# The last attention of a four-layer kernel, from a loop over batches to an unrolled list of slots

## The diff under test

The bodies and loops are replaced by one list of slots that is unrolled on every engine. Slot i = 4b + g belongs to head group g of batch b. In its slot TensorE transposes the probabilities of unit i, makes the scores of unit i+2 and the products of unit i-1; the other work of neighbouring batches is dealt out over the four slots. Projections now run three batches ahead, and the one product for queries and keys of 512 columns is done as two of 256 columns in two slots. Query head rows are transposed in slot 2 for batch b+2, key head rows in slot 0 for batch b+1, both into bank 3. Scores alternate between banks 4 and 5, the output uses bank 0 in place of bank 7. `xn`, `q3_stack` and `k3_parts` get two buffers each and `v3_parts` three. Shapes and data types of the work are the same otherwise.

```diff
-S3_BANK = (4, 5, 3, 4)
-HEAD_ROW_BANK = (5, 3)
+L3_SLOTS = range(-13, UNITS + 4)
+S3_BANK = (4, 5)
...
-        xn = sb("xn", [128, KC, T])
+        xn = sb("xn", [128, 2, KC, T])
...
-        v3_parts = sb("v3_parts", [128, 2, 2, HEADS, V3], FP16)
+        v3_parts = sb("v3_parts", [128, 3, 2, HEADS, V3], FP16)
         q3_hi_part = sb("q3_hi_part", [128, GROUPS, T], FP16)
-        q3_stack = sb("q3_stack", [128, GROUPS, T], FP16)
-        k3_parts = sb("k3_parts", [128, 2, GROUPS, T], FP16)
+        q3_stack = k_rows[:, 0:4].rearrange("p (s c) n -> p s (c n)", s=2).rearrange("p s (g t) -> p s g t", t=T)
+        k3_parts = qk_rows[:].rearrange("p (s c) w n -> p s c (w n)", s=2).rearrange("p s c (g t) -> p s c g t", t=T)
...
-                def l3_project_qk(b):
-                    pe.wait_ge(xn_ready, b + 1)
-                    at_least(pe, qk_g_ready, b)
+                def l3_project(w, b):
+                    if w == 0:
+                        pe.wait_ge(xn_ready, b + 1)
+                        at_least(pe, qk_g_ready, b)
                     for k in range(KC):
-                        i = mm(bank[1][:], xn[:, k], w_qkv_sb[:, k, 0:2 * N], start=(k == 0), stop=(k == KC - 1), skip_group_check=True)
-                    i.then_inc(qkv3_ready, 1)
+                        i = mm(bank[1][:, w * N:(w + 1) * N], xn[:, b % 2, k], w_qkv_sb[:, k, w * N:(w + 1) * N], start=(w == 0 and k == 0), stop=(k == KC - 1), skip_group_check=True)
+                    if w == 1:
+                        i.then_inc(qkv3_ready, 1)
...
+                def l3_head_rows(w, b):
+                    if w == 0:
+                        pe.wait_ge(qk3_ready, b + 1)
+                        at_least(pe, k3_copied, b)
+                    else:
+                        pe.wait_ge(q3_copied, b + 1)
+                    for g in range(GROUPS):
+                        i = nc.tensor.transpose(bank[3][:, g * T:(g + 1) * T], qk_pad[:, w, 4 * g:4 * g + 4].rearrange("p h d -> p (h d)"), identity[:])
+                    i.then_inc(head_rows_transposed, 1)
...
+                for i in L3_SLOTS:
+                    b, g = divmod(i, GROUPS)
+                    if is_unit(i):
+                        l3_transposes(i)
+                    if is_unit(i + 2):
+                        l3_scores(i + 2)
+                    if is_unit(i - 1):
+                        l3_values(i - 1)
+                    if g == 0 and is_batch(b + 1):
+                        l3_head_rows(1, b + 1)
+                    if g < 2 and is_batch(b + 3):
+                        l3_project(g, b + 3)
+                    if g == 1 and is_batch(b - 1):
+                        l3_output_rows(b - 1)
+                    if g == 2 and is_batch(b + 2):
+                        l3_head_rows(0, b + 2)
+                    if g == 2 and is_batch(b - 1):
+                        l3_final(b - 1)
+                    if g == 3 and is_batch(b + 3):
+                        l3_project_v(b + 3)
...
+                for i in L3_SLOTS:
+                    b, g = divmod(i, GROUPS)
+                    if is_unit(i):
+                        l3_prob_highs(i)
+                    if g == 2 and is_batch(b - 1):
+                        l3_output_copy(b - 1)
+                    if is_unit(i + 1):
+                        l3_exponentials(i + 1)
+                    if g == 0 and is_batch(b + 2):
+                        l3_value_highs(b + 2)
+                    if g == 0 and is_batch(b + 1):
+                        l3_key_highs(b + 1)
+                    if g == 1 and is_batch(b + 3):
+                        l3_squares(b + 3)
+                    if g == 2 and is_batch(b + 2):
+                        l3_query_highs(b + 2)
+                    if g == 3 and is_batch(b + 4):
+                        l3_norm(b + 4)
...
+                for b in range(-3, B):
+                    if is_batch(b):
+                        l3_take_x3(b)
+                    if is_batch(b + 3):
+                        l3_head_norms(b + 3)
...
+                for i in L3_SLOTS:
+                    b, g = divmod(i, GROUPS)
+                    if is_unit(i + 2):
+                        l3_maxima(i + 2)
+                    if g == 0 and is_batch(b - 1):
+                        l3_row_sums(b - 1)
+                    if g == 3 and is_batch(b - 1):
+                        l3_out(b - 1)
+                    if is_unit(i):
+                        l3_prob_lows(i)
+                    if g == 0 and is_batch(b - 1):
+                        l3_outputs(b - 1)
+                    if g == 0 and is_batch(b + 2):
+                        l3_value_lows(b + 2)
+                    if g == 1 and is_batch(b + 1):
+                        l3_key_lows(b + 1)
+                    if g == 1 and is_batch(b + 2):
+                        l3_head_scale(b + 2)
+                    if g == 2 and is_batch(b + 3):
+                        l3_head_means(b + 3)
+                        l3_head_gain(b + 3)
+                    if g == 3 and is_batch(b + 2):
+                        l3_query_lows(b + 2)
```

More of the change, by code:

```diff
@@ L322, in at_least @@
                 engine.wait_ge(semaphore, value)
[L324 to L331, removed]
         def is_batch(b):
-            return not isinstance(b, int) or 0 <= b < B
+            return 0 <= b < B
         def unit_group(u):
@@ L641, in l3_project_v @@
                 def l3_project_v(b):
+                    at_least(pe, out_ready, b - 3)
                     at_least(pe, v3_copied, b)
                     for k in range(KC):
-                        i = mm(bank[0][:, 0:N], xn[:, k], w_qkv_sb[:, k, 2 * N:], start=(k == 0), stop=(k == KC - 1), skip_group_check=True)
+                        i = mm(bank[0][:, 0:N], xn[:, b % 2, k], w_qkv_sb[:, k, 2 * N:], start=(k == 0), stop=(k == KC - 1), skip_group_check=True)
                     i.then_inc(v3_projected, 1)
[L647 to L653, removed]
@@ L655, in l3_scores @@
-                def l3_scores(b, g):
-                    at_least(pe, probs3_ready, b * GROUPS + (1 if g == 3 else 0))
+                def l3_head_rows(w, b):
[7 more added lines that the diff above has]
+                    i.then_inc(head_rows_transposed, 1)
@@ L658, in l3_scores @@
+                def l3_scores(n):
+                    b, g = divmod(n, GROUPS)
+                    if g == 0:
+                        pe.wait_ge(k3_copied, b + 1)
+                    at_least(pe, probs3_ready, n - 1)
                     rows = slice(32 * g, 32 * g + 32)
@@ L660, in l3_scores, with l3_transposes @@
                         for part in range(2):
-                            i = mm(bank[S3_BANK[g]][:, j * T:(j + 1) * T], q3_stack[rows, j], k3_parts[rows, part, j], start=(j == 0 and part == 0), stop=(part == 1), skip_group_check=True)
+                            i = mm(bank[S3_BANK[g % 2]][:, j * T:(j + 1) * T], q3_stack[rows, b % 2, j], k3_parts[rows, b % 2, part, j], start=(j == 0 and part == 0), stop=(part == 1), skip_group_check=True)
                     i.then_inc(scores3_ready, 1)
-                def l3_transposes(b, g):
-                    pe.wait_ge(probs3_ready, b * GROUPS + g + 1)
-                    at_least(pe, probs3_t_lo_ready, b * GROUPS + g - 1)
+                def l3_transposes(n):
+                    g = n % GROUPS
+                    pe.wait_ge(probs3_ready, n + 1)
+                    at_least(pe, probs3_t_lo_ready, n - 1)
                     for j in range(4):
@@ L669, in l3_transposes, with l3_values @@
                     i.then_inc(transposed3_ready, 1)
-                def l3_values(b, p, g):
-                    pe.wait_ge(probs3_t_lo_ready, b * GROUPS + g + 1)
+                def l3_values(n):
+                    b, g = divmod(n, GROUPS)
+                    pe.wait_ge(probs3_t_lo_ready, n + 1)
                     if g == 0:
                         pe.wait_ge(v3_copied, b + 1)
-                        at_least(pe, out_ready, b)
+                        at_least(pe, o_ready, b)
                     for j in range(4):
@@ L679, in l3_values @@
                             for w in range(2):
-                                i = mm(bank[7][:, h * V3:(h + 1) * V3], probs3_t[:, g % 2, part, j], v3_parts[:, p, w, h], start=(h == 0 and part == 0 and w == 0), stop=(part == 1 and w == 1), skip_group_check=True)
+                                i = mm(bank[7][:, h * V3:(h + 1) * V3], probs3_t[:, g % 2, part, j], v3_parts[:, b % 3, w, h], start=(h == 0 and part == 0 and w == 0), stop=(part == 1 and w == 1), skip_group_check=True)
                     i.then_inc(outputs3_ready, 1)
@@ L684, in l3_output_rows @@
                     pe.wait_ge(o_ready, b + 1)
+                    pe.wait_ge(v3_copied, min(b + 4, B))
                     for k in range(KC):
-                        i = nc.tensor.transpose(bank[7][:, k * 128:(k + 1) * 128], o_sb[:, k * 128:(k + 1) * 128], identity[:])
```

(113 more changed lines are left out.)

22 lines of the change are left out of this document (removed).

## The computation

```python
xn = _rms_norm(x, g_norm) * (1.0 + scale) + shift      # scale, shift from the condition, per batch
q, k, v = (xn @ W_qkv) split into heads
q = _rms_norm(q, g_q); k = _rms_norm(k, g_k)
attn = softmax(einsum('bhqd,bhkd->bhqk', q, k) * d ** (-0.5))
o = einsum('bhqk,bhkd->bhqd', attn, v)                 # heads side by side again
out = x + o + o @ W_out
```

## Where the time went without the edit

| what | value |
|---|---|
| median of 3 runs | 1272.27 us (1268.02 to 1272.41) |
| the profiled execution: time, span | 1274.74 us, 1273.0 us |
| PE busy | 1058.7 us (83%) |
| DVE busy | 1009.0 us (79%) |
| ACT busy | 779.9 us (61%) |
| POOL busy | 454.2 us (36%) |
| first scores of the last attention (L661) | at 1043.76 us of the span |

### Its profile

One profiled execution on the slowest core, in us unless ns is written; L12 is line 12 of the kernel. 1 busy time (PEld: TensorE's weight loads), 2 busy tenths in 40 slices (PEclk: granted clock), 3 DMA queues, 4 the chain that ended last, 5 costly groups with the idle time before them and its releaser, 6 DMA issues.

```text
span 1273.0 us, 58404 instructions
## 1 busy us (share of the span) xinstructions
PE 1058.7 (83%) x20209; PEld 803.1 (63%) x20209; DVE 1009.0 (79%) x5919; ACT 779.9 (61%) x4134; POOL 454.2 (36%) x1232
## 2 busy tenths in 40 slices
PE   2998888887988888888888888888888779888887
PEld 1444444443457777777777777777777656666766
DVE  0768888785359999999999999999999447777674
ACT  1568788786246666666666666666666337776664
POOL 2446665653412323232323232323222134433440
PEclk9999999999875555555555555555555568888886
DMA  8000000000000000000000000000000000000000
GB/s 316 17 2 2 2 2 2 2 2 1 1 2 2 0 0 0 0 0 0 0 0 0 0 0 0 0 0 0 0 0 0 1 1 6 13 8 8 11 10 14
DMA packets 10854, 13.48 MB, mean 11 GB/s; under 512 B 6036, under 2 KB 8728, under 8 KB 10648
## 3 DMA queue, kind: packets, MB, share of 16 engines
q1 hardware_dynamic: 10792, 12.67, 2.9%
HBM read 10.57 MB, written 2.10 MB: 10 GB/s over the span
## 4 chain that ended last, share of the span: by engine, by line
DVE 43%; PE 33%; ACT 12%; issue 9%; POOL 1%; DMA 1%; SPq 1%; DVEq 0%; ACTq 0%; POOLq 0%
DVE bank L1184 16%; DVE stage_base L1184 6%; PE bank L460 6%; DVE tanh_lo L1215 5%; DVE cubic L1184 4%; PE bank L638 4%; PE bank L527 3%; DVE q_state L1184 3%; PE bank L439 3%; ACT bank L818 3%; PE bank L668 3%; DVE negmax L1128 3%; ACT tanh_hi L817 2%; ACT probs_t L753 2%; PE bank L661 2%
## 5 line engine op out<-in xcount | busy, mean ns | idle before, releaser
L544 PE MATMUL bank<-tanh_hi,coupling_parts 128*128 128x16 f16 x6144 | 250.4, 176 | 100.2 <-ACT tanh_hi L817 81.2
L544 PEld LDWEIGHTS bank<-tanh_hi,coupling_parts 128*128 128x128 bf16 x6144 | 203.9, 105 | 142.2 <-ACT tanh_hi L817 118.7
L817 ACT ACTIVATE tanh_hi<-bank 128x32 f16<-128x32 f32 x512 | 100.9, 197 | 246.1 <-DVE bank L1184 246.1
L1128 DVE TENSOR_REDUCE negmax<-bank 128x2 f32<-128x512 f32 x256 | 170.5, 688 | 66.2 <-PE bank L439 65.2
L558 PE MATMUL bank<-h_split,w_hh_parts 128*128 128x16 f16 x4608 | 205.6, 175 | 2.4 <-DVE h_split L1211 2.3
L558 PEld LDWEIGHTS bank<-h_split,w_hh_parts 128*128 128x128 bf16 x4608 | 177.6, 105 | 4.2 <-DVE h_split L1211 2.7
L1053 POOL TENSOR_TENSOR p_pairs<-p_terms 128x32 f32<-128x32 f32 x127 | 31.8, 251 | 399.9 <-ACT p_terms L829 399.9
L753 ACT ACTIVATE probs_t<-bank 128x512 f32<-128x512 f32 x256 | 149.0, 601 | 20.0 <-PE bank L444 19.1
L560 PE MATMUL bank<-h_split,w_hh 128*128 128x16 f16 x1536 | 154.1, 174 | 0.0
L1084 POOL TENSOR_TENSOR qk_rstd<-qk_mean,minus_half 128x32 f32<-128x32 f32 x16 | 86.8, 5427 | 127.5 <-DVE qk_mean L1349 127.5
L550 PE MATMUL bank<-tanh_lo,coupling 128*128 128x16 f16 x2048 | 130.7, 174 | 0.6
(11 more groups left out here) (168 smaller groups left out, 2800.6 us busy)
## 6 DMA issues: line engine op xcount, KB each, us to landing
mask_rows<-in_cond_rows_dram SPq DMA_DIRECT2D x4, 512.0 KB, 7.5
SEQ<-in_x_seq_dram SPq DMA_DIRECT2D x1, 2048.0 KB, 14.9
out_dram<-v_batch SPq DMA_DIRECT2D x16, 128.0 KB, 1.7
cand_all<-in_x_cbn_dram SPq DMA_DIRECT2D x3, 512.0 KB, 7.6
w_hh_sb<-in_w_hh_dram SPq DMA_DIRECT2D x1, 768.0 KB
w_ih_sb<-in_w_ih_dram SPq DMA_DIRECT2D x1, 768.0 KB
w_qkv_sb<-in_w_qkv_dram SPq DMA_DIRECT2D x1, 768.0 KB
cand_all<-in_x_cbn_dram SPq DMA_DIRECT2D x2, 256.0 KB, 4.0
```

Source lines behind the costliest of these rows:

```text
L544: mm(bank[s % 2][:, m * B:(m + 1) * B], coupling_parts[:, part, k, m * 128:(m + 1) * 128], tanh_hi[:, s % 2, k * B:(k + 1) * B], start=(pa ...
L817: activation(tanh_hi[:, s % 2], q_psum(s), ACT.Tanh).then_inc(tanh_hi_ready, 1)
L1128: nc.vector.tensor_reduce(negmax0[:, u % 2, :, j], bank[i % 3][:].rearrange("p (c k) -> p c k", c=KC), AXIS_X, ALU.max, negate=True).then_ ...
```

## On the chip

The edit saved 1.4% of the run time.

| | before | after |
|---|---|---|
| median | 1272.34 us (4 runs) | 1255.93 us (1248.69 to 1259.08, 4 runs) |
| ratio | 1 | 0.9862, 95% interval 0.9821 to 0.9903 |
| the profiled execution: time, span | 1274.74, 1273.0 us | 1259.08, 1257.3 us |
| last of the VectorE products before the last attention ends | 1026.9 us | 1035.4 us |
| from there to the end ("the stage") | 246.1 us | 221.9 us |

A forecast was written before the change was run, and what follows sets the result against it. TensorE's queue was taken to set the last attention's pace, with VectorE and ScalarE leaving little slack afterwards. 1272 - 25 (1.7 us over 15 batches) + 3 at the start = 1250 us, range 1236 to 1264.

The forecast's parts named there:

- The main cause: Last attention: most of TensorE's 1.6 us of waiting and of the half-clock projection's excess, 1.0 to 1.2 us a batch, goes.
- The projection: Query and key projection in the last attention: at full clock two halves take about 2.06 us or rather less, not 3.01.
- The batch: Last attention: 12.0 us a batch from 13.7, PE's work about 11, uneven VectorE and ScalarE slots adding; saves 25 us.
- The start: Start of the last attention: third projection before the first scores, first maxima queued behind a head scale; about 3 us lost.
- The sum: Whole kernel: 1272 us less 25 over 15 batches of the last attention, plus 3 at its start, giving 1250 us.
- The way to a slower kernel: Last attention: ScalarE's highs and exponentials stop TensorE every slot, half clock spreads, 0.5 us more a batch, 1283 us; slower 0.06.

## Review

### Why the prediction was right, and where it was off

Forecast: 1250 us (1236 to 1264), from a batch of 12.0 us in place of 13.7 and 3 us lost at the start.

**The main cause.** The new order of work takes away waits of TensorE in the last attention, and with them its half clock. In before, TensorE waited in each batch 0.60 and 0.32 us for the parts of the probabilities ahead of the products with the values, and 0.63 us for the output; then the granted clock stood at 0.50 (1.2 GHz) while the projection of queries and keys ran. Afterwards the clock is 1.00 (2.4 GHz) from 1060 to 1200 us, and a batch takes 12.13 us in place of 13.7. Undoing one line of it, so that a slot's products with the values wait for the transposes of the same slot, took the kernel to 1419.35 us at a clock of 0.66. Unrolling the old order alone brought 4.0 us in the stage and no clear gain in the whole (ratio 0.990 to 1.002).

Most of the gain is the clock. With only the output's wait covered, in the old order, the stage fell by 14.3 of the 24.2 us; a batch took 13.2 to 13.4 us where the clock fell and 12.0 where it held, with the same waits. So the half clock costs 1.2 to 1.4 us a batch (1.0 to 1.2 were forecast), and the covered wait gives about 0.4. What decides in which batches the clock falls isn't shown. The new buffers and the projections' lead of three batches came with the new order and were not tried apart from it.

The Trainium skill, "TensorE: Matmul & The Clock Gate", section "What's actually happening", has the clock halved by default and released by activity. The stage agrees with it: 0.50 behind the waits of before, 1.00 where one wait of 0.62 us a batch is left.

**The projection.** It was said that at full clock the projection takes about 2.06 us or less in place of 3.01. It took 1.03 and 1.11 us in two halves, 2.14 together. The halves themselves bring nothing: as one product of 512 columns in the new order it took 1.96 us, with the stage 2 us longer.

**The batch.** 12.0 us was said, 12.13 measured. The number is partly luck, since the reason was partly wrong: I took TensorE for 11 us of work, and VectorE and ScalarE, with their uneven slots, for what lifts the batch to 12. TensorE is the limit, busy for 133.68 of 140 us, which is 11.6 us a batch, and its one wait is 0.62 us for the output copy; VectorE and ScalarE are busy for 115.36 and 113.72 us.

**The start.** 3 us were said to be lost; from the last of VectorE's products ahead of the stage to the first scores it went from 16.9 to 19.8 us, 2.9 more.

**The sum.** For the stage 22 us were forecast, and 24.2 came; some 3 of these are one batch of before that took 16.74 us at a clock of 0.70, which a typical period of 13.7 us leaves out. The whole got 16.4, because the changed stage begins 8.5 us later in the profiled execution of after, and the prediction took the part ahead of it as unchanged. Of the 8.5 us, 4.8 go back to a stop of TensorE of 6.67 us in the first attention, which waited for no other engine; the rest arises where the clock is near its half ahead of the recurrence, in a part whose end differed by 10 us between two kernels without that stop. With the loads of the head gains in the middle of the recurrence the new order took 1245.13 us and the old one, edited in the same way, 1271.23: 26.1 us apart. So the forecast of 1250 us is close to 1255.93 by two errors that offset each other in part, a stage gain taken 2 us too small and a loss elsewhere taken as zero.

**The way to a slower kernel** was a stop of TensorE in every slot. It didn't come, since units are transposed one slot ahead of their use. In the run that gave up this lead (1419.35 us) TensorE stopped 24 times in 140 us, for 1.6 us each, on VectorE's low parts rather than on ScalarE.

### What to carry to other kernels

Short waits of TensorE can cost more than their own time: look at the granted clock of the stretch behind them, check it against the length of equal products in two stretches, and price the work there at both clocks. To fill a wait, have the work of one unit wait for nothing that was begun in the same slot. When a change is worth more in its own stage than in the whole, compare the start of that stage in both traces before doubting the mechanism: a rewrite of one stage can shift when the code of another arrives.

### What the runs showed of the hardware

**Code and a load of small packets.** The engines' code comes over DMA queues of its own (q8 and q14, "instruction", below), and it came late where a load in many small packets ran beside it. The view of the transfers of after, from 40 to 64 us, shows 3073 packets of under 512 B (64 B each, for 0.19 MB) beside a single fetch on the queue q8. In the row of the rate (40 slices of 0.6 us) the load runs at about 7 GB/s until it ends at about 62 us; the fetch is the slice with 34 GB/s just ahead of that, and TensorE goes on at 64.48 us:

```profile
GB/s 7 11 16 7 7 7 7 7 7 7 14 16 27 17 13 12 7 7 7 7 7 7 7 7 7 7 20 7 7 7 7 7 7 7 6 7 34 1 0 0
DMA packets 3075, 0.22 MB, mean 9 GB/s; under 512 B 3073, under 2 KB 3073, under 8 KB 3073
...
q1 hardware_dynamic: 3073, 0.19, 6.9%
q8 instruction: 1, 0.02, 0.2%
q14 instruction: 1, 0.01, 0.1%
```

With the load moved to the middle of the recurrence this fetch, the first on q8 in the whole trace, lands at about 47 us in both programs. With the load in its old place it lands at 60 to 62 us in the three profiles of the new program, and TensorE stops; in those of the old order it lands at about 56, 58 and 47 us, and TensorE doesn't. So the load and a late fetch go together in five profiles of six, and a fetch by 58 us was early enough. Why it is later still in the new program isn't settled, and that q8 carries TensorE's code is inferred from these times.

Where the load was moved to the start of the recurrence, the engines stood for 23.7 us. In the middle of the recurrence 4128 such packets pass from 547 us on with no fetch among them, and no wait of TensorE's matmuls is longer than 0.6 us. The Trainium skill, "Runtime: NRT & Kernel Launch", section "Instruction fetch mechanics", says that an engine fetches its code through a DMA queue of its own and that crossing a block of it is mostly hidden. Here it wasn't hidden: 6.67 and 23.7 us of waiting were seen, and both went when the loads were where no code is fetched.

**One order, two rates.** In the old order with the projection put ahead of the output's wait, the same four records of the projection took 1.98 us in some batches and 3.1 to 3.8 in the others, behind the same waits. And the clock column can mislead: before has 1.00 from 60 to 80 us, while its products take 1.93 us there and 1.07 behind it.
